# Another order of the opening: modulations, context keys and Q projection of a two-block attention kernel

### What is the reference?

```python
def ada_ln(x, c, W_ss, b_ss):                 # of the tokens, and of the 64 context rows
    h = (x - mean(x)) / sqrt(var(x) + 1e-5)
    scale, bias = split(silu(c) @ W_ss + b_ss)    # one modulation per use
    return (1 + scale) * h + bias
xq, xkv = ada_ln(x, cond, Wss_q, bss_q), ada_ln(ctx, cond, Wss_kv, bss_kv)
q = xq @ Wq + bq
k, v = split(xkv @ Wkv + bkv)                 # 16 heads of 16
x = x + softmax(q @ k.T / 4) @ v @ Wp + bp
...                                           # block L1: self-attention, cross-attention, FFN
```

### What was edited?

TensorE's warm-up is longer and placed ahead of the first modulation. The context's transposes go behind the first modulation's rows, and the second modulation's rows ahead of chunk 0's transposes. The context keys are computed ahead of the whole Q projection, and the values ahead of the third modulation. ScalarE and VectorE take their work in the matching order, GpSimd fills two buffers earlier and takes chunk 1's root ahead of the low keys' spread, and `x` of chunk 1 is loaded one place earlier.

```diff
@@ sync
-            sp.dma_start(bc[:, 0, :], ...).then_inc(bv_in, 16)
             sp.dma_start(x_tok[:, QB:TB], t["x"][1]).then_inc(x_in[1], 16)
+            sp.dma_start(bc[:, 0, :], ...).then_inc(bv_in, 16)
@@ gpsimd
             nc.gpsimd.memset(stems[:], 0.0).then_inc(fills_made, 1)
+            nc.gpsimd.memset(maxT[:].bitcast(F32), 0.0).then_inc(fills_made, 1)
+            nc.gpsimd.memset(ones[:], 1.0).then_inc(fills_made, 1)
...
-            nc.gpsimd.memset(maxT[:].bitcast(F32), 0.0).then_inc(fills_made, 1)
-            nc.gpsimd.memset(ones[:], 1.0).then_inc(fills_made, 1)
             pool.wait_ge(const_in, 16)
             chunk_root(0, 1)
             low_context(0)
+            chunk_root(1, 1)
             pool.wait_ge(ktx_step, 3)
             spread_heads(0, 1, ktx_low[:, 0], kbd_low)
-            chunk_root(1, 1)
@@ tensor
+            warm_up(3)
+            pe.wait_ge(stems_ready, 1)
             warm_up(2)
+            modulation_rows(0)
             pe.wait_ge(const_in, 16)
             pe.wait_ge(ctx_hat_ready, 1)
             for k, src in enumerate((ctx_hat, ctx_tok)):
                 ...
             last.then_inc(ctxT_full, 1)
-            warm_up(1)
-            pe.wait_ge(stems_ready, 1)
-            modulation_rows(0)
             modulation_turn(0)
-            warm_up(1)
+            modulation_rows(1)
             pe.wait_ge(xh_ready[0], 1)
             turn_rows(0)
-            modulation_rows(1)
             modulation_turn(1)
-            pe.wait_ge(wq_in, 16)
-            pe.wait_ge(xT_ready[0], DB)
-            project(w_q0, 0, 0, q_full[0])
             pe.wait_ge(kv0_in, 16)
             pe.wait_ge(ctxT_ready, 1)
             context_keys(0)
-            project(w_q0, 0, 1, q_full[0])
+            pe.wait_ge(wq_in, 16)
+            pe.wait_ge(xT_ready[0], DB)
+            for o in range(DB):
+                project(w_q0, 0, o, q_full[0])
+            context_values(0)
             modulation_rows(2)
-            context_values(0)
             modulation_turn(2)
@@ vector
+            dve.wait_ge(x_in[0], 16)
+            chunk_spreads(0, 0)
             dve.wait_ge(ctx_step, 4)
             nc.vector.tensor_scalar(ctx_hat[0:LK], ...).then_inc(ctx_hat_ready, 1)
-            dve.wait_ge(x_in[0], 16)
-            chunk_spreads(0, 0)
             chunk_centre(0, 0)
@@ scalar
             take_modulation(0)
+            take_modulation(1)
             act.wait_ge(ada_ready, 1)
             modulated(0, ADA_Q, 0)
-            take_modulation(1)
-            high(0, 0, "L0_xcond_bq", q_full[0], q_high[0])
             context_keys(0)
-            high(0, 1, "L0_xcond_bq", q_full[0], q_high[0])
+            for o in range(DB):
+                high(0, o, "L0_xcond_bq", q_full[0], q_high[0])
             take_modulation(2)
```

More of the change, by code:

```diff
@@ L269, in _ @@
             sp.dma_start(w_kv0[:], t["w_kv0"]).then_inc(kv0_in, 16)
+            sp.dma_start(x_tok[:, QB:TB], t["x"][1]).then_inc(x_in[1], 16)
             sp.dma_start(bc[:, 0, :], t["bc"][0:D].partition_broadcast(P)).then_inc(bv_in, 16)
-            sp.dma_start(x_tok[:, QB:TB], t["x"][1]).then_inc(x_in[1], 16)
             sp.dma_start(w_ada[:, ADA_1], t["w_ada"][ADA_1]).then_inc(ada_in[ADA_1], 16)
```

### What did one profiled run look like?

The page is one execution under the profiler, slowest core; times in us unless marked ns, Lnnn a source line. Parts: engine busy times, 40 slices in busy tenths (PEclk is TensorE's granted clock), DMA queues, the critical chain, the costliest instruction groups (busy, mean ns, idle before and its releaser), DMA issues.

```text
span 188.0 us, 3113 instructions; the slowest of 8 cores (185.3 to 188.0 us)
## 1 busy us (share of the span) xinstructions
PE 176.2 (94%) x1187; PEld 114.2 (61%) x1187; DVE 114.3 (61%) x263; ACT 95.9 (51%) x192; POOL 41.4 (22%) x53
## 2 busy tenths in 40 slices
PE   6498899999999999989989999999999999999994
PEld 2154476666777785658655445454344578757994
DVE  2735995355434847987999777787510128294690
ACT  5005594605263134827546997766887623441730
POOL 1310759200000102099601000000400091005000
PEclk9859999999999999999999999999999999999999
DMA  6999876895000000615816910000000000000001
GB/s 93 287 297 317 274 172 143 232 313 129 0 0 3 0 2 0 142 29 134 201 40 197 323 60 0 3 1 0 1 3 0 2 5 0 0 0 3 0 0 56
DMA packets 6734, 16.28 MB, mean 87 GB/s; under 512 B 1248, under 2 KB 1856, under 8 KB 6208
## 3 DMA queue, kind: packets, MB, share of 16 engines
q1 hardware_dynamic: 6352, 13.93, 27.4%
q0 software_dynamic: 288, 2.10, 3.5%
q10 hardware_dynamic: 80, 0.07, 0.1%
HBM read 9.48 MB, written 0.26 MB: 52 GB/s over the span
## 4 chain that ended last, share of the span: by engine, by line
PE 80%; DVE 8%; DMA 6%; ACT 2%; issue 2%; SPq 0%; DVEq 0%; ACTq 0%
PE ps L708 10%; PE ps L718 9%; PE ps L694 7%; PE ps L477 6%; PE ps L489 6%; DMA w_ada<-in_w_ada 4%; PE ps L916 4%; PE ps L554 4%; PE ps L545 4%; PE ps L562 4%; PE ps L926 3%; DVE negmax_half L1136 2%; PE ps L535 2%; PE ps L518 2%; DVE w_q L1208 2%; PE ps L471 2%
## 5 line engine op out<-in xcount | busy, mean ns | idle before, releaser
L1136 DVE TENSOR_REDUCE negmax_half<-ps 128x1 f32<-128x512 f32 x64 | 40.5, 682 | 8.0 <-PE ps L694 7.7
L1411 ACT ACTIVATE probs<-ps 128x512 f32<-128x512 f32 x64 | 34.5, 598 | 13.4 <-PE ps L708 12.9
L694 PE MATMUL ps<-ka,qm 96*128 96x512 f32 x64 | 22.8, 425 | 0.8 <-issue 0.8
L708 PE MATMUL ps<-qm,ka 97*128 97x512 f32 x64 | 23.3, 445 | 0.1
L718 PE MATMUL ps<-probs,w_ada 128*32 128x256 f32 x256 | 20.0, 390 | 0.0
L708 PEld LDWEIGHTS ps<-qm,ka 97*128 97x128 f32 x64 | 9.8, 188 | 12.8 <-ACT probs L1411 10.7
L323 POOL TENSOR_TENSOR rstd<-spread,minus_half 128x4 f32<-128x4 f32 (+1 forms) x6 | 5.2, 867 | 54.5 <-DVE spread L969 39.6
L694 PEld LDWEIGHTS ps<-ka,qm 96*128 96x128 f32 x64 | 12.0, 189 | 6.4 <-DVE negmax_half L1136 2.7
L1277 ACT ACTIVATE probs<-ps 128x512 f32<-128x512 f32 x16 | 8.5, 598 | 13.2 <-PE ps L510 13.2
L987 DVE TENSOR_REDUCE negmax<-ps 128x16 f32<-128x1024 f32 x8 | 9.7, 1222 | 6.4 <-PE ps L489 6.1
L489 PE MATMUL ps<-kbd,qkT 128*128 128x512 f32 x48 | 12.1, 398 | 1.4 <-DVE qkT L979 1.4
(11 more groups left out here) (168 smaller groups left out, 320.5 us busy)
## 6 DMA issues: line engine op xcount, KB each, us to landing
ka<-qkT SPq DMA_DIRECT2D x48, 128.0 KB, 2.4
w_ada<-in_w_ada SPq DMA_DIRECT2D x4, 512.0 KB, 8.3
x_tok<-in_x SPq DMA_DIRECT2D x2, 512.0 KB, 8.2
w_sa<-in_w_sa SPq DMA_DIRECT2D x1, 1024.0 KB, 14.5
w_ca<-in_w_ca SPq DMA_DIRECT2D x1, 1024.0 KB, 8.7
xT<-in_w POOLq DMA_DIRECT2D x1, 1024.0 KB, 8.2
xh<-in_w POOLq DMA_DIRECT2D x1, 1024.0 KB, 12.3
bc<-in_bc SPq DMA_DIRECT2D x1, 768.0 KB, 12.9
```

What stands on the lines that cost most here:

```text
L694: nc.tensor.matmul(job_bank(("scores", u)), qm[0:MAX_ROW, g, hp, s, i * P:(i + 1) * P], ka[0:MAX_ROW, 2 * g + s, h * CH:(h + 1) * CH], sta ...
L708: nc.tensor.matmul(ps[:, T_BANKS[u % len(T_BANKS)], :].rearrange("p (e n) -> p e n", e=2), ka[0:MAX_ROW + 1, 2 * g + s, kb * P:(kb + 1) * ...
L1136: nc.vector.tensor_reduce(negmax_half[:, h, g, n:n + 1], job_bank(("scores", u)), AX.X, ALU.max, negate=True).then_inc(sa_job_taken, 1)
L1411: nc.scalar.activation(to, ps[:, T_BANKS[u % len(T_BANKS)], :], ACT.Exp, scale=SCALE).then_inc(sa_exp_done, 1)
```

### What were the times without the change?

| | |
|---|---|
| median of 3 runs | 189.74 us (189.52 to 190.85) |
| profiled execution | 189.99 us; span 188.0 us on the slowest core (core 3; all cores 185.3 to 188.0) |
| busy | PE 176.2 us (94%), DVE 114.3 (61%), ACT 95.9 (51%), POOL 41.4 (22%) |
| chain that ended last | PE 80%, DVE 8%, DMA 6%, ACT 2%, issue 2% |
| `w_ada` of the first modulation landed | 9.18 us |
| `w_ada`, time from issue to landing | 6.3 / 8.3 / 11.5 us (min, median, max of four); 9.0 median of the three before 30 us; the second was issued at 2.59 |
| `xh` of chunk 0 centred | 10.23 to 11.61 us |
| row transposes of chunk 0 | 12.80 to 14.71 us |
| context's scaled copy `ctxT` | 16.71 to 17.84 us |
| ScalarE's two steps on the keys (L1297, L1301) | 19.10 to 19.96 us |
| both halves of Q projected (L477) | 16.04 to 17.93, and 18.90 to 20.84 us |
| projection of chunk 1 (L477) begins | 30.57 us in the chain (30.41 in the timeline) |

### What was predicted before the run?

The prediction took TensorE's opening as bound by a chain through modulation weights and context keys; scores start about 1.6 us earlier, about 1.25 survives ScalarE's copies, so 189.7 - 1.25 is about 188.5 us, range 187.3 to 189.6.

### Faster or slower?

Run time went up by 1.4%.

The change made the kernel slower: 193.07 us (median of four) against 189.98 us, a ratio of 1.0135 with a 95% interval of 1.0093 to 1.0177. The median is over all four executions, 193.43, 192.36, 206.79 and 192.71 us. The profiled execution took 193.43 us.

A forecast was written before the change was run, and what follows sets the result against it.

The forecast's parts named there:

- The step that failed: TensorE's opening: busy up to the modulation rows, it gets the full clock, taking some 0.5 us off rows and transposes.
- the forecast of 22.3 us for the scores: TensorE, with values, third modulation and its turn ahead, reaches the scores at 22.3 us, about 1.6 us earlier.
- The loss forecast behind it: ScalarE's key copies start at about 22.0 us; chunk 1's projection waits, leaving about 1.25 of 1.6 us gained.
- The named way to lose: Second modulation's weights land near 14 us, hold the transposes, Q projection and copies slide: about 190.1 us; no separate chance.
- the forecast gain of 1.2 us: Whole kernel: the gain left at chunk 1's projection, about 1.25 us, carried to the end by a nearly always busy TensorE.

### Why was the prediction wrong?

I forecast 188.5 us, a small gain, and 0.06 for slower by over 1%. The kernel became 1.35% slower, 193.07 us against 189.98.

**The main cause.** TensorE's clock is low while the context keys and the Q projection run, because the new order has taken the work out of the waits around them. Once the second modulation has been transposed, TensorE idles for 1.78 us while VectorE finishes its scale and bias and scales the context; half of the Q projection used to fill that stretch. In the profiled execution after, five of the eight cores had a granted clock of 0.50, which is 1.2 GHz, for part or all of the Q projection, which took 5.35 to 6.11 us there and 3.65 on the other three. On two of the five the clock fell right behind this idle stretch; on three it had fallen before, behind waits for the modulation weights, and stayed low through the idle stretch, the keys and most of Q. The kernel before with the keys moved ahead of Q, and nothing else of the change, took 193.03 us, a ratio of 1.0151, and on six of its eight cores the clock fell behind the idle stretch. The changed kernel with two otherwise useless products put into the idle stretch took 190.15 us, a ratio of 0.9997; of the changed kernel's cores 8 of 24 had a mean clock near 0.97, of this one's none of 80. The edit that makes the idle stretch makes the loss, and filling the stretch takes it away, with the order of the real work left as changed. A third product, put into the wait for the second modulation's weights, raised the share of cores with a mean clock of 0.995 or more from 56 of 80 to 67 of 72, but the time went only to 190.06 us, a ratio of 0.9976: the wait ahead of the keys is the costly one.

**The step that failed.** The prediction said that TensorE, kept busy up to the modulation rows, would have the full clock, and then costed everything behind them, keys and Q included, at the full clock too. The slowest core did run its first modulation rows in 0.67 us instead of 1.11, but its transposes still took 1.90. That the clock would last was never worked out from the new order. The clock is not won once by a longer warm-up: on the slowest core after, TensorE had idled for 1.96 us ahead of the first modulation's rows and 0.87 ahead of the second's, the clock fell during the transposes, it stayed at 0.50 from 16 to 20 us, with 1.78 us more of idling ahead of the keys, and it was 0.57 over 20 to 24 us. The Trainium skill states the rule behind this in "TensorE: Matmul & The Clock Gate", Part 1: "the default state is throttled, and activity releases the throttle." By that rule an order that takes work out of a waiting stretch puts the clock at risk, and these runs agree: in the profiled execution after, no single wait of TensorE in the opening was longer than 2.0 us on any core, yet five of the eight cores had a mean clock below 0.995.

The prediction also misread the warm-up, as two products added, of about 0.9 us each at the low clock, and no other work. The kernel before had three products ahead of the first modulation and one behind its turn; the changed one has five ahead and none behind. The one taken out stood in a wait: it took 1.92 us ahead of the transposes on the slowest core before. And 0.9 us is the length of a product at the full clock; at the low one it is 1.9 (on that core 1.92, where one put into the same place of the changed kernel took 1.02).

**Its size.** The slowest core after began its scores at 26.97 us, a core of the same execution at the full clock at 21.37. Of these 5.60 us, the Q projection is 5.67 - 3.49 = 2.18, the keys 1.94 - 1.08 = 0.86, the transposes 1.90 - 1.03 = 0.87, later weights of the second modulation 12.70 - 11.13 = 1.57, small steps the rest. The clock is 3.9 of the 5.6. Against the forecast of 22.3 us for the scores, the slowest core was 4.7 late: 3.9 for the clock and 12.70 - 11.6 = 1.1 for the second modulation's weights, less 0.3 for the rest.

**What was right, at the full clock.** I had the second modulation's weights used at 11.6 us, keys done at 16.4, Q at 19.85 and scores at 22.3. The full-clock core began 0.5 us earlier (11.13) and had 15.8, 19.3 and 21.37: the sum holds within half a microsecond beyond that. The loss forecast behind it, because ScalarE's key copies wait for the third modulation and chunk 1's projection then waits for ScalarE, came as well: the way from the first scores to the end grew from 164.0 to 164.4 us (185.7 - 21.37 = 164.3 on the full-clock core), where I had 0.35.

**The named way to lose** was late weights of the second modulation. They cost 1.57 us between those two cores and 1.1 against the forecast, and so are a part of the slowest core's delay, but they are not the main cause: the keys moved alone, with the transposes ahead of those weights' rows as before, lost just as much.

**One core stood for eight.** The sum was made on one core, while the metric is the slowest of eight. With both idle stretches filled, 67 of 72 cores kept the clock, and their median span was 186.0 us, against 186.6 for all cores of the kernel before; in five of the nine executions behind these numbers the slowest core was one of the 67. Yet the kernel took 190.06 us, a ratio of 0.9976, which its interval (0.9947 to 1.0004) does not tell from no change. In its profiled execution the slowest core was the one whose first weights landed last, at 10.69 us against 9.18 in the execution profiled before. That the scatter of the weights is what takes the gain rests on this one execution. By this run the forecast gain of 1.2 us was too large even with the clock kept.

**Left open.** With half of Q back ahead of the keys and the rest of the change kept, the kernel took 191.26 us, a ratio of 1.0034 (0.9996 to 1.0072). In its profiled execution two of the eight cores still lost the clock. On all eight TensorE waited 0.97 or 0.98 us before the first scores for GpSimd's part of the keys, behind GpSimd's root (the inverse square root of chunk 1's variances), which the change had put ahead of it. No run takes these two costs apart in the time. Nor did any run try the other parts of the change alone: the earlier buffers, the earlier load of `x`, the context's transposes behind the first modulation.

### What carries over to other kernels?

When an order is changed, draw TensorE's idle stretches of the new order before costing anything by durations from the old one, and count the warm-up products that it takes out as well as those that it adds: a product that filled a wait was also holding the clock, and what runs behind the wait may take up to twice as long. Read the granted clock of every core, since the slowest core sets the time, and here it was one that lost the clock or got its weights last; check the clock by the length of a known product too. Cheap filler products inside a wait are a quick test of whether a loss is the clock.

### What did the runs show of the hardware that was not expected?

The clock fell after idle stretches of some 2 us broken by short work, though the view of waits shows no single one above 2.0 us on the changed kernel. With the keys moved alone, the slowest core had the full clock back from 16 to 18 us and lost it again after 1.76 us of idling ahead of the keys.

The granted clock on record is 1.00 at the start of the span on every core, but the first two warm-up products took 3.78 us on six of the eight cores of the kernel before, twice the 1.88 that the two filler products ahead of the keys took at the full clock. So a clock of 1.00 on record does not by itself show that TensorE ran at full speed; in the kernel before three cores with a mean of 0.999 or more still ran their first modulation rows in 1.10 or 1.11 us.

VectorE and GpSimd slowed each other in the two spreads of the keys over the heads, which are the same product of two SBUF operands on each. Overlapped, as before, VectorE's took 2.43 us and GpSimd's 2.82. One behind the other, as after, they took 1.58 and 2.04, while GpSimd's root, now beside VectorE's spread, took 1.47 us instead of 1.01. The prediction had the overlapped lengths; this gave the keys' branch some 0.85 us, but off the path, since Q came last. On all eight cores of each profile the lengths are the same within 0.01 us. The Trainium skill, "SBUF — State Buffer", Who interferes with whom, says that a tensor_tensor with both inputs in SBUF contends with GpSimd's reads, and the rows agree; here both were stretched, each by less than the other's own length. Record by record, VectorE's second product took 1.52 us beside GpSimd's spread and 0.68 beside the root, and GpSimd's two took 1.37 and 1.49 us against 1.04.
